# Softmax sums of the last two batches inverted on 128 partitions and moved back by DMA; the quantiser's bias parts made on GpSimd

**Trace summary.** The page is one execution under the profiler, slowest core; times in us unless marked ns, Lnnn a source line. Parts: engine busy times, 40 slices in busy tenths (PEclk is TensorE's granted clock), DMA queues, the critical chain, the costliest instruction groups (busy, mean ns, idle before and its releaser), DMA issues. The chain is left out here.

```text
span 1668.6 us, 28399 instructions
## 1 busy us (share of the span) xinstructions
PE 1508.6 (90%) x10909; PEld 977.0 (59%) x10910; DVE 1293.0 (77%) x2072; ACT 980.4 (59%) x1241; POOL 638.3 (38%) x956
## 2 busy tenths in 40 slices
PE   6989999999995289999999999779979999999855
PEld 5853333333385279999999999645523333333544
DVE  5889999999665856667665564389789999999687
ACT  4637888888832134444444444345548888888444
POOL 3314555555122135344342332254324444443120
PEclk9989999999996589999999999989979999999987
DMA  7974455555263022222222221169634555554103
GB/s 237 328 237 99 122 123 123 123 123 123 66 262 101 30 64 85 82 77 84 78 83 92 72 77 36 44 216 291 212 96 121 123 122 123 123 123 103 34 1 101
DMA packets 118710, 198.58 MB, mean 119 GB/s; under 512 B 29536, under 2 KB 63648, under 8 KB 117552
## 3 DMA queue, kind: packets, MB, share of 16 engines
q1 hardware_dynamic: 84352, 111.75, 21.7%
q0 software_dynamic: 33360, 83.94, 19.5%
q10 hardware_dynamic: 864, 1.08, 0.2%
HBM read 117.77 MB, written 77.87 MB: 117 GB/s over the span
## 5 line engine op out<-in xcount | busy, mean ns | idle before, releaser
L1105 ACT ACTIVATE i_room<-a_ring 128x1024 f32<-128x1024 f32 x512 | 522.8, 1027 | 132.7 <-PE a_ring L1047 132.6
L451 DVE TENSOR_REDUCE logit<-a_ring 128x2 f32<-128x1024 f32 x484 | 576.6, 1220 | 25.8 <-PE a_ring L445 25.5
L1059 PE MATMUL a_pout<-i_room,values 128*17 128x256 f32 x4096 | 321.1, 386 | 0.7 <-ACT i_room L1105 0.7
L1740 ACT ACTIVATE e_full<-e_pH,b1T 128x320 f32<-128x320 f32 x256 | 135.1, 528 | 246.6 <-PE e_pH L1681 235.9
L1689 PE MATMUL e_pY<-fc_w,e_hid_hi 128*128 128x512 f32 x640 | 237.1, 407 | 0.6 <-DVE e_hid_lo L1793 0.6
L1047 PE MATMUL a_ring<-i_qk 64*128 64x512 f32 x768 | 194.6, 503 | 2.2 <-DVE logit L451 1.5
L1690 PE MATMUL e_pY<-fc_w,e_hid_lo 128*128 128x256 f32 x640 | 179.8, 281 | 0.0
L445 PE MATMUL a_ring<-i_qk 64*128 64x512 f32 x712 | 165.0, 460 | 7.4 <-DVE a_pout L1154 6.6
L1047 PEld LDWEIGHTS a_ring<-i_qk 64*128 64x128 f32 x768 | 72.7, 186 | 168.7 <-DVE logit L451 103.5
L1801 POOL DMA_INDIRECT w<-normed,slot_get x80 | 83.7, 1046 | 226.0 <-PE fc_turned L1666 199.9
L1793 DVE TENSOR_TENSOR e_hid_lo<-e_full,e_hid_hi 128x640 fp32r<-128x640 f32 x128 | 118.9, 929 | 55.5 <-ACT e_hid_hi L1749 55.5
(11 more groups left out here) (331 smaller groups left out, 2527.0 us busy)
## 6 DMA issues: line engine op xcount, KB each, us to landing
ks<-i_room SPq DMA_DIRECT2D x64, 256.0 KB, 4.2
outs<-a_osb SPq DMA_DIRECT2D x64, 256.0 KB, 2.7
qs<-i_room SPq DMA_DIRECT2D x60, 256.0 KB, 5.2
fc_raw<-in_L_ffn_fc_w SPq DMA_DIRECT2D x15, 1024.0 KB, 5.4
i_qk<-ks POOLq DMA_DIRECT2D x84, 128.0 KB, 3.4
i_qk<-qs POOLq DMA_DIRECT2D x84, 128.0 KB, 3.5
BIG<-outs SPq DMA_DIRECT2D x64, 128.0 KB
ytok<-r_zeros SPq DMA_DIRECT2D x8, 1024.0 KB, 10.3
```

Source lines behind the costliest of these rows:

```text
L451: return e.tensor_reduce(nmax[:, :].rearrange("p (x y t) -> p x y t", x=2, y=2)[:, :, p, t], bank[:, :, :], AX.X, ALU.max, negate=True)
L1059: mm = e.matmul(pout[n % 2][32 * h:32 * h + VW, at], v[:, b * TPB + t, g * HG + h, :], pexp[t][:, h, at], start=(t == 0 and half == 0), st ...
L1105: e.activation(pexp[t][:, 2 * p:2 * p + 2, :], score_bank(n * U + i)[:, :, :], ACT.Exp).then_inc(exped, 1)
L1740: e.activation(full[s % 2][:, h * WIDE:(h + 1) * WIDE], pH[h][:, 0:WIDE], ACT.Silu, bias=S.b1T[:, n * KF + f:n * KF + f + 1]).then_inc(act, 1)
```

**Old kernel.**

- median of 3 runs: 1672.97 us (1670.31 to 1673.71)
- the profiled execution's own time: 1670.61 us
- its span in the trace: 1668.6 us
- mean granted TensorE clock: 0.943

**Task.**

```python
# attention of both layers, per batch b and head r (layer 0 with biases)
weights = softmax(q @ k.T / 4)
out = weights @ v
x = x + tanh(g_xattn[l]) * (merge_heads(out) @ output_map)

# feed-forward of layer 1: x is the residual stream, h its layernorm
def fake_quant_fp8(t):
    amax = jnp.max(jnp.abs(t))
    scale = 448.0 / jnp.maximum(amax, 1e-12)
    q = (t * scale).astype(jnp.float8_e4m3fn).astype(jnp.float32)
    return q / scale
x = x + tanh(g_ffn[1]) * (einsum('bsd,od->bso', fake_quant_fp8(h), fake_quant_fp8(weight)) + bias)
```

**Change tried.** The sums of the last two batches no longer come back one DMA per group in the attention stage. At the start of `route` and `merge` SyncE loads them from DRAM with four DMAs, 32 rows by 128 tokens each, onto the four quarters of the partitions of a new tile `late`; VectorE inverts `late` (128x128) in the place where it inverted 32x512, and SyncE moves the four pieces back within SBUF into the 32 rows of `rec`. ScalarE's cut into the high part then waits for those four DMAs. In `route` the clearing of `ytok` is issued behind them, from a zero buffer an eighth as long that the DMA reads eight times. In `quantise` the product, two roundings and two differences that make the bias's three rows, and the three copies into `lifts`, go from VectorE to GpSimd, as a chain of eight instructions that starts once the scale is known; TensorE waits for its end ahead of the first output product, as it waited for VectorE's before.

```diff
--- before.py
+++ after.py
@@ -864,11 +864,14 @@
 
 
     ROWS = slice(0, EARLY_BATCHES * H), slice(EARLY_BATCHES * H, B * H)
+    LATE_ROWS = (B - EARLY_BATCHES) * H
+    LATE_LOADED = 16 * G * (B - EARLY_BATCHES) + 16 * TPB
 
     def __init__(self, S, l):
         self.S, self.ctx = S, ExitStack()
         sb = lambda name, shape, dt=F32: self.ctx.enter_context(S.nc.sbuf_tensor(f"d{l}_{name}", shape, dt))
         self.den, self.rec = sb("den", [P, SEQ]), sb("rec", [P, SEQ])
+        self.late = sb("late", [P, TPB * self.LATE_ROWS])
         self.parts = [sb(f"parts{j}", [P, SEQ], F32R) for j in range(2)]
         self.pick = sb("pick", [P, P, DH], F32R)
         self.back = [S.sem(f"d{l}_back{j}") for j in range(2)]
@@ -879,14 +882,30 @@
         e.tensor_copy(self.pick[:, :, :], self.S.ident[:, :].rearrange("p (h o) -> p h o", o=1).broadcast_to([P, P, DH])
                       ).then_inc(self.picked, 1)
 
-    def invert(self, e, part):
-        batches = (EARLY_BATCHES, B - EARLY_BATCHES)[part]
-        e.wait_ge(self.back[part], 2 * 16 * G * batches)
-        e.reciprocal(self.rec[self.ROWS[part], :], self.den[self.ROWS[part], :]).then_inc(self.inverted, 1)
-
-    def cut_high(self, e, part):
-        e.wait_ge(self.inverted, part + 1)
-        e.activation(self.parts[HI][self.ROWS[part], :], self.rec[self.ROWS[part], :], ACT.Copy).then_inc(self.high, 1)
+    def late_pieces(self):
+        return [(self.late[c * self.LATE_ROWS:(c + 1) * self.LATE_ROWS, :], slice(c * P, (c + 1) * P)) for c in range(TPB)]
+
+    def load_late(self, e, outs):
+        rows = outs[EARLY_BATCHES * G:B * G, :, DH, :].rearrange("n h t -> (n h) t")
+        for piece, tokens in self.late_pieces():
+            e.dma_start(piece, rows[:, tokens]).then_inc(self.back[LATE], 16)
+
+    def restore_late(self, e):
+        e.wait_ge(self.inverted, 2)
+        for piece, tokens in self.late_pieces():
+            e.dma_start(self.rec[self.ROWS[LATE], tokens], piece).then_inc(self.back[LATE], 16)
+
+    def invert_early(self, e):
+        e.wait_ge(self.back[EARLY], 2 * 16 * G * EARLY_BATCHES)
+        e.reciprocal(self.rec[self.ROWS[EARLY], :], self.den[self.ROWS[EARLY], :]).then_inc(self.inverted, 1)
+
+    def invert_late(self, e):
+        e.wait_ge(self.back[LATE], self.LATE_LOADED)
+        e.reciprocal(self.late[:, :], self.late[:, :]).then_inc(self.inverted, 1)
+
+    def cut_high_late(self, e):
+        e.wait_ge(self.back[LATE], self.LATE_LOADED + 16 * TPB)
+        e.activation(self.parts[HI][self.ROWS[LATE], :], self.rec[self.ROWS[LATE], :], ACT.Copy).then_inc(self.high, 1)
 
     def copy_high(self, e, part):
         e.wait_ge(self.inverted, part + 1)
@@ -984,7 +1003,8 @@
                     back = division.back[EARLY if n // G < EARLY_BATCHES else LATE]
                     e.wait_ge(oput[n % 2], 16 * (n // 2 + 1))
                     e.dma_start(out_rows(S, n // G, n % G), S.outs[l][n, :, 0:DH, :]).then_inc(back, 16)
-                    e.dma_start(division.den[n * HG:(n + 1) * HG, :], S.outs[l][n, :, DH, :]).then_inc(back, 16)
+                    if n // G < EARLY_BATCHES:
+                        e.dma_start(division.den[n * HG:(n + 1) * HG, :], S.outs[l][n, :, DH, :]).then_inc(back, 16)
 
                 def load_first(n):
                     e.wait_ge(inputs.blank, 2 * (n + 1))
@@ -1158,7 +1178,7 @@
                         turn_maxima(m // U)
                 if l == 1:
                     quantise_weight()
-                division.invert(e, EARLY)
+                division.invert_early(e)
                 division.copy_high(e, EARLY)
                 division.cut_low(e, EARLY)
                 for b in range(SCALED_AHEAD):
@@ -1206,7 +1226,7 @@
         pY = [ps(f"pY{j}", [P, TPB, D]) for j in range(2)]
         pL = ps("pL", [P, TPB, E])
         pD = ps("pD", [P, SEQ])
-        zeros, zeroed, cleared = sb("zeros", [P, ZROWS, D]), sem("zeroed"), sem("cleared")
+        zeros, zeroed, cleared = sb("zeros", [P, 1, D]), sem("zeroed"), sem("cleared")
         kept = sem("kept")
         yd, upd, trh, hte, ld, lkept = (sem(x) for x in ("yd", "upd", "trh", "hte", "ld", "lkept"))
 
@@ -1264,14 +1284,16 @@
                     if b + 1 < B:
                         nb.activate(e, b + 1, S.X[:, tiles(b + 1), :], S.BIG[:, tiles(b + 1), :])
                     if b == -1:
-                        division.cut_high(e, LATE)
+                        division.cut_high_late(e)
 
             @block.sync
             def _(e):
+                division.load_late(e, S.outs[0])
+                division.restore_late(e)
                 e.wait_ge(zeroed, 1)
                 for b in range(B):
                     e.dma_start(S.ytok[E * CAP + b * ZROWS * P:E * CAP + (b + 1) * ZROWS * P, :].rearrange("(p r) d -> p r d", p=P),
-                                zeros[:, :, :]).then_inc(cleared, 16)
+                                zeros[:, :, :].broadcast_to([P, ZROWS, D])).then_inc(cleared, 16)
                 for b in range(B):
                     nb.wait(e, b)
                     e.dma_start(S.normed[b * SEQ:(b + 1) * SEQ, :].rearrange("(t p) d -> p t d", p=P),
@@ -1301,7 +1323,7 @@
                             nb.wait(e, i - 2)
                         nb.stats(e, i, i % 2, x)
                         if i == 0:
-                            division.invert(e, LATE)
+                            division.invert_late(e)
                         if i == 1:
                             division.cut_low(e, LATE)
                         if i + SCALED_AHEAD < B:
@@ -2113,6 +2135,11 @@
         yd, upd, maxed, wtr, wte = (sem(x) for x in ("yd", "upd", "maxed", "wtr", "wte"))
 
         with nc.Block() as block:
+            @block.sync
+            def _(e):
+                division.load_late(e, S.outs[1])
+                division.restore_late(e)
+
             @block.tensor
             def _(e):
                 def spread(b):
@@ -2213,7 +2240,8 @@
         pA, pB = ps("pA", [1, P]), ps("pB", [P, 1])
         pY = [ps(f"pY{j}", [P, TPB, D]) for j in range(2)]
         turned, factored, oned = sem("turned"), sem("factored"), sem("oned")
-        MOST, FACTOR, SCALE, LIFTED = 1, 5, 6, 17
+        MOST, FACTOR, SCALE, LIFTED = 1, 5, 6, 8
+        lifted = sem("lifted")
         scaled, masked, made, added, rounded = (sem(x) for x in ("scaled", "masked", "made", "added", "rounded"))
         trv, vte, yd, fin = (sem(x) for x in ("trv", "vte", "yd", "fin"))
         st = [sem(f"st{j}") for j in range(2)]
@@ -2233,6 +2261,24 @@
                 e.memset(ones[:, :], 1.0).then_inc(oned, 1)
                 e.memset(floor[:, :], -LEAST).then_inc(oned, 1)
                 e.memset(lifts[:, :], 0.0).then_inc(oned, 1)
+                e.wait_ge(oned, 3)
+                e.wait_ge(factored, SCALE)
+                c = Chain(lifted)
+                e.tensor_scalar(lift[:, :], S.w["fb_b"][0:rows, :], S.wscale[0:rows, 0:1], scale[0:rows, 0:1], ALU.mult, ALU.mult).then_inc(c.up(), 1)
+                e.wait_ge(c.sem, c.k)
+                e.tensor_copy(lift1[:, :], lift[:, :]).then_inc(c.up(), 1)
+                e.wait_ge(c.sem, c.k)
+                e.tensor_tensor(rest1[:, :], lift[:, :], lift1[:, :], ALU.subtract).then_inc(c.up(), 1)
+                e.wait_ge(c.sem, c.k)
+                e.tensor_copy(lifts[0:1, :], lift1[0:1, :]).then_inc(c.up(), 1)
+                e.wait_ge(c.sem, c.k)
+                e.tensor_copy(lift2[:, :], rest1[:, :]).then_inc(c.up(), 1)
+                e.wait_ge(c.sem, c.k)
+                e.tensor_tensor(rest2[:, :], rest1[:, :], lift2[:, :], ALU.subtract).then_inc(c.up(), 1)
+                e.wait_ge(c.sem, c.k)
+                e.tensor_copy(lifts[32:33, :], lift2[32:33, :]).then_inc(c.up(), 1)
+                e.wait_ge(c.sem, c.k)
+                e.tensor_copy(lifts[64:65, :], rest2[64:65, :]).then_inc(c.up(), 1)
 
             @block.scalar
             def _(e):
@@ -2290,7 +2336,7 @@
                 e.wait_ge(factored, FACTOR)
                 e.matmul(pB[:, :], ones[:, :], factor[:, :], start=True, stop=True).then_inc(turned, 1)
                 turn_rounded(0)
-                e.wait_ge(factored, LIFTED)
+                e.wait_ge(lifted, LIFTED)
                 for b in range(B):
                     output(b)
                     if b + 1 < B:
@@ -2338,26 +2384,12 @@
                 e.tensor_copy(scale[:, :], pB[:, :]).then_inc(c.up(), 1)
                 e.wait_ge(c.sem, c.k)
                 e.reciprocal(rscale[:, :], scale[:, :]).then_inc(c.up(), 1)
-                e.tensor_scalar(lift[:, :], S.w["fb_b"][0:rows, :], S.wscale[0:rows, 0:1], scale[0:rows, 0:1], ALU.mult, ALU.mult).then_inc(c.up(), 1)
                 e.wait_ge(c.sem, c.k)
                 e.tensor_tensor(inv1[:, :], rscale[:, :], S.wrscale[:, :], ALU.mult).then_inc(c.up(), 1)
                 e.wait_ge(c.sem, c.k)
                 e.tensor_tensor(inv[:, :], inv1[:, :], S.tg[:, 3:4], ALU.mult).then_inc(c.up(), 1)
                 mask(0)
```

(13 more changed lines are left out.)

**Predicted.** VectorE was taken to set the pace in `merge` and in `quantise` from the first rounding, TensorE in `route`. Gains of 1.6 + 0 + 1.45, about 3.1 us, gave 1669.9 us, between 1667.0 and 1673.2 us.

**After the run.** New time over old: 0.9967, so close to no change.

| | before | after |
|---|---|---|
| median, 20 executions each | 1671.31 us (1666.78 to 1675.61) | 1665.52 us (1659.94 to 1671.66) |
| ratio, 95% interval | | 0.9967 (0.9956 to 0.9977) |
| the profiled execution's own time | 1670.61 us | 1669.82 us |
| mean granted TensorE clock in it | 0.943 | 0.939 |

The account below looks back on a forecast made before the run.

Parts of the forecast that it names:

- A gain of 3.1 us: Whole kernel: 1.6 us in `merge`, 0 in `route` and 1.45 us in `quantise`, giving 1669.9 us; within 0.2% had chance 0.48.
- the three places: `merge`, `route` and `quantise`, where the change was said to act, with gains of about 1.6, 0 and 1.45 us.
- The gain in `merge`: `merge`: inversion 2.5 us shorter, less VectorE's wait of 0.8 us at the low cut; gain about 1.6 us.
- wait 0.8 us for the high part: `merge`: VectorE reaches the low cut at about 1580.3 us, the high part is ready near 1581.1 us.
- 2 us had been taken: `merge`: the four moves back land some 2 us after their issue, which takes about 2.6 us.
- whenever the inversion ends: `route`: TensorE sets the pace, VectorE's second scaling follows a spread made only after TensorE's product; gain about 0.
- The rival: `route`: zeros in 1 KB pieces, issued late, delay `normed`'s stores and the end by some 5 us, 1675 us; slower: 0.09.
- the mechanism: `quantise`: first rounding waits behind the bias's parts, ScalarE's factor is ready earlier, VectorE keeps the pace; about 1.45 us gained.
- GpSimd's chain: `quantise`: takes 4 to 5.5 us from 1621.5 us and ends before the first output product, at about 1629.5 us.

**Why the prediction was wrong, and where it was right.**

**What made the kernel faster.** Three stretches on the path to the end are shorter: VectorE's work in `merge` by 2.4 us, the start of `route` by 0.5 us, and the start of the last stage by 1.0 us, 3.9 us of the 5.8 us (interval 3.8 to 7.4 us) that the whole change measured. The largest is the inversion of the late sums: 0.92 us on 128 partitions instead of 3.35 us on 32, in a stage in which VectorE has no gap between its first update and its last. The stretches follow the edits in every trace: `merge` takes 43.2 to 44.0 us in the six with the new inversion there and 45.7 to 45.8 us in the five without, `route` 11.6 us in four and 12.1 us in seven, the start of the last stage 11.0 us in six and 12.0 us in five.

**The direction was right, the size was not.** A gain of 3.1 us, just under 0.2%, was held likeliest, and 0.33% came. The 3.1 us were counted from 1672.97 us, a median of only three runs; over twenty the kernel before takes 1671.31 us. So of the 4.4 us between the forecast 1669.9 us and the measured 1665.52 us, 1.7 us is the starting point and 2.7 us the gain. Of the 2.7 us, the three places explain 0.8 us (`merge` 0.8 us more than forecast, `route` 0.5 us more, `quantise` 0.5 us less); 1.9 us lie outside them. With all three sized rightly the sum would have given about 1669.1 us, still inside the range, which went down to 1667.0 us: what carried the result out of it is the starting point and the gain that no stretch holds, which is open below.

**The gain in `merge` was undersized: 1.6 us forecast, 2.4 us measured.** The forecast let VectorE wait 0.8 us for the high part, as the four moves would land at about 1580.5 us. VectorE waited 0.35 us, and not for the DMAs: ScalarE takes the high cut behind a normalisation that ends at 1579.93 us, and started it 0.02 us later. The moves were issued from 1576.10 us on within 2.51 us, as forecast, so the last landed at most 1.3 us behind the end of its issue; 2 us had been taken. In `route`, where ScalarE does wait for the moves, it starts 1.2 us behind that end. The smaller wait is 0.45 us of the 0.8 us; the rest is that VectorE came to the low cut sooner than forecast, 8.2 us behind the first update instead of 8.5 us. In six traces with the new division in `merge` VectorE's wait was 0.25 to 0.98 us and the stretch 43.2 to 44.0 us instead of 45.7 us. With this division alone changed the kernel took 1669.11 us against 1670.83 us, ratio 0.9990 (0.9981 to 0.9999).

**That `route` gains nothing "whenever the inversion ends" was wrong by 0.5 us.** The forecast said that VectorE's second scaling follows a spread which TensorE makes only behind its product. In the trace of before that spread was complete at 473.43 us, and the scaling started at 473.75 us without any idle time ahead of it: VectorE's own row of work, inversion, first scaling and update, set its start. VectorE had no gap there either, from the first update to 480.03 us. TensorE's pace comes in only once VectorE is faster: the inversion sheds 2.4 us, and most of it comes back as a wait of 2.03 us for the spread. The spread itself comes 0.3 us sooner, as the first scaling, whose buffer it needs, no longer stands behind a long inversion. So the second scaling starts 7.83 us behind the first update instead of 8.35 us. The rival, that the later zeros hold up the stage, did not come: the stage's last logits are kept 61.0 us after the first update, 61.6 us before (60.8 to 61.0 us in the four traces with the new `route`, 60.9 to 61.9 us in the seven without), although the eight stores of zeros start 10.7 us later (474.15 us instead of 463.46 us). With layer 0 alone changed the kernel took 1669.66 us against 1670.83 us, ratio 0.9993 (0.9982 to 1.0003).

**In `quantise` the mechanism was right, and GpSimd's chain was undersized.** The first rounding starts 1.49 us sooner, 1.45 us were forecast. But GpSimd's chain, forecast at 4 to 5.5 us, took 8.4 us and ended 0.5 us behind the turned rows, so that only 1.0 us reaches the first output product. With VectorE idle or in one-column instructions, GpSimd's are fast (0.57 and 0.39 us for 96x256); beside VectorE's rounding the same cast takes 1.48 us and one row of 256 takes 1.27 us. That last cast starts at 1626.61 us, behind the rounding step that VectorE began at 1626.21 us, and ends at 1627.88 us, 0.26 us behind that step's end; the cast at 1622.66 us too ends 0.26 us behind VectorE's step. The Trainium skill, in "SBUF — State Buffer", section "Who interferes with whom", says that a VectorE instruction with two inputs in SBUF contends with a GpSimd instruction that reads SBUF, and that the second to start is blocked and not slowed. By that rule, the trace agrees: the rounding step has two SBUF inputs, and the cast's end follows VectorE's by 0.26 us. It isn't only those steps: the one-row copy at 1625.80 us, beside a masking instruction of VectorE with a single input (1625.32 to 1626.29 us), ends 0.25 us behind it. From its third instruction on, each of GpSimd's ends 0.24 to 0.54 us behind the end of the VectorE instruction that was running when it started, in this trace and in the other five with the chain on GpSimd. No run takes VectorE's work away to show the chain without it. With the bias's parts alone changed the kernel took 1669.20 us against 1670.83 us, ratio 0.9988 (0.9979 to 0.9997), and in a second measurement 0.9994 (0.9983 to 1.0006).

**What stays open.** 1.9 us of the 5.8 us lie in none of the three stretches. With `merge` and the bias's parts changed together and `route` as before, the kernel measured 0.9960 (0.9945 to 0.9974) and 0.9967 (0.9954 to 0.9979), where the two stretches in their traces are worth 3.5 us (0.9979) and 2.8 us (0.9983); with each alone it measured 0.9990, 0.9988 and 0.9994. The kernel before, measured against itself, gave 1.0001 (0.9990 to 1.0012). Both divisions together, with the bias left to VectorE, measured 0.9972 (0.9962 to 0.9983), where the stretches are worth 3.0 us, 0.9982, which its interval holds. So a gain of some 2 us that comes only with `merge` and the bias changed together is likely real, but its cause is not shown. A higher clock is one candidate. The mean granted clock over all executions was 0.943 for that pair against 0.941 for the kernel before, in both measurements, but 0.943 against 0.943 where the whole change gained 6.4 us. The traces don't decide it: the two executions of the pair that were profiled took 1666.85 and 1667.96 us, the two of the kernel before 1670.61 and 1669.43 us, which is no more apart than the stretches make. The last stage varies a lot besides: in the execution with the fastest profile of the whole change (1662.16 us) the last stage took 35.64 us behind the first output product, in the slowest (1669.82 us) 40.16 us, and the kernel before had 37.54 and 38.44 us. One trace of a kernel can't separate that spread from an effect of 2 us.

**What to carry to other kernels.**

An elementwise instruction over few partitions and many columns is worth spreading over all partitions, even at the price of a DMA there and one back, where its engine has no gap and the DMAs run beside other work of that engine. What is shed counts only up to the point where the engine must wait for another: of 2.4 us, `merge` kept all and `route` 0.5 us. So forecast the consumer's wait from every instruction ahead of it in its engine's order, not from the landing alone. Before work is given to GpSimd, look at what VectorE does in the same microseconds: where they overlap as here, count each of its instructions to the end of VectorE's and a little beyond (0.24 to 0.54 us here). And where the forecast gain is 0.2% of the time, a starting point from three runs is as uncertain as the gain.

**What the runs showed of the hardware.**

**The reciprocal's time goes by columns and not by elements.** 96x512 and 32x512 took 3.3 us both, 128x128 took 0.92 us: a quarter of the columns with the same number of elements as 32x512.

**A store from SBUF in pieces of 1 KB keeps 82% of the rate and costs 2.3 times the issue.** The zeros' eight DMAs of 1 MB went from 8 KB pieces to 1 KB pieces, read from a short buffer several times over. In the slices of `route` the two forms show as follows, GB/s by fortieths of 455 to 530 us, before and then after:

```profile
GB/s 49 54 121 72 103 398 415 424 415 419 393 419 419 424 415 376 347 328 76 0 0 280 0 0 48 240 0 0 131 149 0 227 53 0 168 111 0 0 0 149
```

```profile
GB/s 62 0 153 62 93 15 0 0 0 18 52 336 340 345 345 340 347 336 346 334 350 338 345 342 334 350 340 344 43 165 114 0 262 18 0 214 66 0 0 4
```

The plateau falls from about 419 to about 343 GB/s. That goes with the pieces and not with reading one buffer again: in the kernel before, from 484 to 489 us, the stores of `normed` alone, in 1 KB pieces from rows of their own, moved 334 GB/s. The eight issues take 19.37 us instead of 8.25 us. Neither shows in the time here, since nobody waits for the zeros before the stage's end.

**TensorE's clock decides how long a stage's first product lasts.** The first output product of `merge` (16 matmuls) took 5.26 us before, where the granted clock was 0.50 from 1567 to 1569 us (1.2 GHz) and 0.70 over the whole product, and 3.69 us after, at 1.00 (2.4 GHz), behind the same wait of 1.8 us at the barrier. In `route` it was the other way round (a first update 3.73 us behind the first matmul at 1.00 before, 5.33 us at 0.69 after). Six of the nine further traces have the long form in `route` and none has it in `merge`, whatever was changed: such a difference between two traces is no effect of the change.
